# Moving the gate product of a WKV recurrence to GpSimd, dequantizing between its steps, and grouping low-rank matmuls by rows

**Profiler page.** The page is one execution under the profiler, slowest core; times in us unless marked ns, Lnnn a source line. Parts: engine busy times, 40 slices in busy tenths (PEclk is TensorE's granted clock), DMA queues, the critical chain, the costliest instruction groups (busy, mean ns, idle before and its releaser), DMA issues.

```text
span 6100.5 us, 75237 instructions; the slowest of 8 cores (6053.6 to 6100.5 us)
## 1 busy us (share of the span) xinstructions
PE 5699.5 (93%) x27408; PEld 2588.0 (42%) x27408; DVE 1606.3 (26%) x1903; ACT 2172.7 (36%) x3320; POOL 356.8 (6%) x673
## 2 busy tenths in 40 slices
PE   4786989988899999999999999999999999999996
PEld 2442434344343444444444444444444444444443
DVE  4544764838567462210000000000000000000000
ACT  6763645556464633203303213212212222222201
POOL 0001111021110102210000000000000000000000
PEclk9898999999999999999999999999999999999998
DMA  7877878687887969976446446445445545545543
GB/s 224 295 205 243 262 255 279 235 288 237 283 261 258 298 193 326 313 247 195 162 153 196 161 154 197 155 160 192 158 161 183 171 157 176 176 159 163 178 145 131
DMA packets 319047, 1278.90 MB, mean 210 GB/s; under 512 B 38287, under 2 KB 38543, under 8 KB 287824
## 3 DMA queue, kind: packets, MB, share of 16 engines
q1 hardware_dynamic: 246816, 991.09, 49.9%
q0 software_dynamic: 71872, 283.00, 14.6%
HBM read 1115.44 MB, written 167.77 MB: 210 GB/s over the span
## 4 chain that ended last, share of the span: by engine, by line
PE 70%; DMA 15%; issue 6%; ACT 4%; DVE 4%; POOL 1%; DVEq 0%; ACTq 0%; SPq 0%; POOLq 0%
PE pb L640 29%; PE pb L612 28%; DMA qs<-wq 11%; PE pb L572 8%; DMA qs<-wat 2%; PE pb L618 2%; PE pb L592 1%; ACT xt L844 1%; DVE qo L690 1%; ACT yb L911 1%; DMA wh<-wab 1%; DMA x1d<-xs 1%; DVE xs L707 0%; PE pb L552 0%; PE pb L603 0%
## 5 line engine op out<-in xcount | busy, mean ns | idle before, releaser
L612 PE MATMUL pb<-xnh,wh 128*128 128x512 bf16 x8192 | 1862.6, 379 | 6.3 <-DMA wh<-wfb 5.2
L612 PEld LDWEIGHTS pb<-xnh,wh 128*128 128x128 bf16 x8192 | 796.1, 97 | 990.9 <-issue 13.9
L572 PE MATMUL pb<-mxkv,wh 128*128 128x512 bf16 x4096 | 946.3, 393 | 200.1 <-DMA wh<-wab 107.3
L640 PE MATMUL pb<-wh,mxkv 128*128 128x512 bf16 x4096 | 891.6, 379 | 0.0
L572 PEld LDWEIGHTS pb<-mxkv,wh 128*128 128x128 bf16 x4096 | 408.2, 101 | 724.1 <-issue 286.9
L640 PEld LDWEIGHTS pb<-wh,mxkv 128*128 128x128 bf16 x4096 | 400.1, 98 | 481.0 <-issue 3.5
L690 DVE SCALAR_TENSOR_TENSOR qo<-qs,sc 128x1024 bf16<-128x1024 int32 x256 | 312.5, 1224 | 881.1 <-DMA qs<-wq 881.0
L1058 ACT ACTIVATE mxkv<-pb,cv 128x512 bf16<-128x512 f32 x256 | 174.3, 682 | 991.7 <-PE pb L618 991.7
L592 PE MATMUL pb<-wh,gt 128*128 128x512 bf16 x2048 | 469.5, 390 | 49.0 <-ACT xnh L903 34.3
L572 PE MATMUL pb<-mxr,wh 128*128 128x512 bf16 x2048 | 456.6, 384 | 24.5 <-DVE mxr L659 16.8
L831 DVE COPY mxr<-pb 128x512 f32<-128x512 f32 x64 | 41.2, 686 | 1590.0 <-PE pb L646 1590.0
(11 more groups left out here) (100 smaller groups left out, 3807.4 us busy)
## 6 DMA issues: line engine op xcount, KB each, us to landing
wh<-wfb SPq DMA_DIRECT2D x1024, 512.0 KB, 3.9
wh<-wab SPq DMA_DIRECT2D x448, 512.0 KB, 9.6
qs<-wq POOLq DMA_DIRECT2D x256, 512.0 KB, 12.6
xs<-x SPq DMA_DIRECT2D x64, 1024.0 KB, 11.2
wfb<-qo POOLq DMA_DIRECT2D x256, 256.0 KB, 9.5
xs<-x1d SPq DMA_DIRECT2D x64, 1024.0 KB, 6.9
wab<-wh SPq DMA_DIRECT2D x64, 512.0 KB, 9.9
x1d<-xs POOLq DMA_DIRECT2D x32, 1024.0 KB, 6.9
```

The lines of the kernel that those rows point to most:

```text
L572: li = tensor.matmul(bk, WH[n % NR][:, s * TT:(s + 1) * TT], rhs, start=(s == 0), stop=(s == ND - 1))
L612: li = tensor.matmul(bk, WH[n % NR][:, s * TT:(s + 1) * TT], XNB[:, s, :], start=(s == 0), stop=False)
L640: li = tensor.matmul(obk[t], x2tile(s)[:, t * TT:(t + 1) * TT], WH[n % NR][:, k * 512:(k + 1) * 512], start=(s == 0), stop=False)
```

**Old kernel.**

- timed runs: median 6313.33 us (6171.28 to 6610.53, 3 runs)
- the profiled execution: 6102.06 us, span of its slowest core 6100.5 us
- TensorE busy, whole span: 5699.5 us (93%)
- VectorE / ScalarE / GpSimd busy: 1606.3 / 2172.7 / 356.8 us
- up to 2390 us (attention): TensorE busy 2041.9 us
- 2390 to 6100 us (feed-forward): TensorE busy 3657.6 of 3710 us
- one attention block, 1241 to 1504 us: TensorE busy 234.87 of 263 us, VectorE 163.77, ScalarE 146.74, DMA share 0.80, 261 GB/s
- down product, L640 on mxkv: 4096 matmuls, 891.6 us busy

**Computes.**

```python
# x: (2, 16384, 2048); each core: 4096 tokens of 2048
def attn(x, ...):
    last_x = shift(x)                                   # the token before
    k, v, r = ((x*m + last_x*(1-m)) @ W.T for (m, W) in ...)
    sr = sigmoid(r)
    wkv = wkv_scan(exp(time_decay), time_first, k, v)   # linear recurrence over tokens
    return (wkv * sr) @ Wo.T

def ffn(x1, ...):
    w = (q - 7.5) * repeat(scale, 64)                   # both weights are int32 in 0..15
    y1 = x1 @ w_up + b_up + (x1 @ lora_a) @ lora_b      # rank 16, 8192 wide
    y2 = relu(y1) @ w_down + b_down + low-rank part
    return y2

x = x + layernorm(attn(layernorm(x)))
x = x + layernorm(ffn(layernorm(x)))
```

**Modification.** The gate product leaves VectorE's stream for GpSimd's, with its own semaphore. Of the dequantized half units of a block, 7 instead of 9 lie in R and 13 instead of 18 behind it (6 in block 1); eight more lie behind the even steps 0 to 14 of the recurrence, and GpSimd stores and loads them, and the attention's token tiles, between its gates. Four up units share one group of low-rank matmuls, each in its own 32 rows of the array, issued within the first of the four; the small operand is copied to four row groups. Transposes, two token loads and ScalarE's norms come at other units.

```diff
-DQ_R = 9
-DQ_O = 18
+DQ_R = 7
+DQ_O = 13
+DQ_1 = 6
+DQ_AT_K = [0, 2, 4, 6, 8, 10, 12, 14]
-T_AT_O = [3, 5, 9, 13]
+T_AT_O = [1, 5, 9, 13]
...
-        o[b] = min(DQ_O, left)
-        left -= o[b]
+        o[b] = min(DQ_1 if b == 1 else DQ_O, left)
+        left -= o[b] + len(DQ_AT_K)
...
-                put_x(o + 5, ("X", b + 1, 2))
-                put_x(o + 8, ("X", b + 1, 3))
+                put_x(r + 15, ("X", b + 1, 2))
+                put_x(o + 4, ("X", b + 1, 3))
...
+            def gate(n):
+                b, i = divmod(n, ND)
+                z = n % 2
+                gpsimd.wait_ge(a_rec, n + 1)
+                gpsimd.wait_ge(v_num2, n + 1)
+                if i == 0 and b > 0:
+                    gpsimd.wait_ge(w_free, unit[("O", b - 1, ND - 1)] + 1)
+                gpsimd.tensor_mul(GT[:, i * 512:(i + 1) * 512], PV[z], P[z]).then_inc(p_g, 1)
...
-                for t in range(TBT):
-                    token_store("A", b - 1, t, x1d, TBT * (b - 1) + t + 1)
+                for i in range(ND):
+                    if i > 0:
+                        gate(ND * b + i - 1)
+                    if i in (4, 5, 10, 11):
+                        t = (4, 5, 10, 11).index(i)
+                        token_store("A", b - 1, t, x1d, TBT * (b - 1) + t + 1)
+                    if i - 1 in DQ_AT_K:
+                        q_store(u)
+                        q_load(u + NQ)
+                        u += 1
+                gate(ND * b + ND - 1)
...
-                    bk = take(st, 0, a_relu, NH * b + i + 1)
+                    if i % 4 == 0:
+                        ubk = [take(("U", b, i + g), 0, a_relu, NH * b + i + g + 1) for g in range(4)]
                     for s in range(ND):
-                        li = tensor.matmul(bk, WH[n % NR][:, s * TT:(s + 1) * TT], XNB[:, s, :],
-                                           start=(s == 0), stop=False)
+                        li = tensor.matmul(ubk[i % 4], WH[n % NR][:, s * TT:(s + 1) * TT], XNB[:, s, :],
+                                           start=(i % 4 == 0 and s == 0), stop=(i % 4 > 0 and s == ND - 1))
...
-                    tensor.matmul(bk, BUPX[:, i * TT:(i + 1) * TT], L1E, start=False, stop=True).then_inc(pe_u, 1)
+                    if i % 4 == 0:
+                        for g in (1, 2, 3, 0):
+                            r = slice(32 * g, 32 * g + RK)
+                            li = tensor.matmul(ubk[g], BUPX[r, (i + g) * TT:(i + g + 1) * TT], L1E[r, :],
+                                               start=(g > 0), stop=(g == 0), tile_position=(32 * g, 0))
+                        li.then_inc(pe_u, 1)
...
-                vector.tensor_copy(L1E[0:RK, :], pbank(("L1", b))[0:RK, :]).then_inc(v_l1, 1)
+                for g in range(4):
+                    vector.tensor_copy(L1E[32 * g:32 * g + RK, :], pbank(("L1", b))[0:RK, :]).then_inc(v_l1, 1)
...
+                    if b > 0 and i in DQ_AT_K:
+                        dequant()
...
                     if i == 7:
                         n0 = tile_moments(nxt[0])
+                        if b > 0:
+                            tile_norm(nxt[0], n0)
                     if i == 11:
                         n1 = tile_moments(nxt[1])
+                        if b > 0:
+                            tile_norm(nxt[1], n1)
                 if b > 0:
-                    tile_norm(nxt[0], n0)
-                    tile_norm(nxt[1], n1)
-                    evac_o(b - 1, 0)
                     tile_out(nxt[0])
                     tile_norm(nxt[2], tile_moments(nxt[2]))
+                    evac_o(b - 1, 0)
                     tile_out(nxt[1])
+                    tile_norm(nxt[3], tile_moments(nxt[3]))
                     evac_o(b - 1, 1)
                     tile_out(nxt[2])
-                    tile_norm(nxt[3], tile_moments(nxt[3]))
                     evac_o(b - 1, 2)
```

More of the change, by code:

```diff
@@ L274, in build_program @@
         v_num2 = sem("v_num2")
-        v_g = sem("v_g")
+        p_g = sem("p_g")
         v_dq = sem("v_dq")
@@ L486, in token_store @@
                     x_st[xsn[(kind, b, t)] % 2], 16)
+            def gate(n):
[6 more added lines that the diff above has]
+                gpsimd.tensor_mul(GT[:, i * 512:(i + 1) * 512], PV[z], P[z]).then_inc(p_g, 1)
             gpsimd.dma_start(out=AUPB, in_=aup_in).then_inc(lora_in, 16)
             gpsimd.dma_start(out=ADNB, in_=adn_in).then_inc(lora_in, 16)
+            for n in range(ND):
+                gate(n)
             for i in range(ND):
@@ L500, in _ @@
                     u += 1
-                for t in range(TBT):
-                    token_store("A", b - 1, t, x1d, TBT * (b - 1) + t + 1)
-            gpsimd.wait_ge(v_pad, 2)
-            gpsimd.dma_start(out=BUPX[0:RK, :], in_=bupx_in).then_inc(bx_in, 16)
+                for i in range(ND):
[9 more added lines that the diff above has]
+                gate(ND * b + ND - 1)
+            gpsimd.wait_ge(v_pad, 1)
+            for g in range(4):
+                gpsimd.dma_start(out=BUPX[32 * g:32 * g + RK, :], in_=bupx_in).then_inc(bx_in, 16)
             gpsimd.dma_start(out=BDNX[0:RK + 1, :], in_=bdnx_in).then_inc(bx_in, 16)
@@ L589, in _ @@
                         if e2 == 0:
-                            tensor.wait_ge(v_g, ND * b + s + 1)
+                            tensor.wait_ge(p_g, ND * b + s + 1)
                         for t in range(TBT):
@@ L600, in _ @@
                     tensor.wait_ge(v_set, 5)
-                    bk = take(st, 0, v_l1, b + 1)[0:RK, :]
+                    bk = take(st, 0, v_l1, 4 * (b + 1))[0:RK, :]
                     for s in range(ND):
@@ L609, in _ @@
                     wait_unit(tensor, n)
-                    bk = take(st, 0, a_relu, NH * b + i + 1)
+                    if i % 4 == 0:
+                        ubk = [take(("U", b, i + g), 0, a_relu, NH * b + i + g + 1) for g in range(4)]
                     for s in range(ND):
-                        li = tensor.matmul(bk, WH[n % NR][:, s * TT:(s + 1) * TT], XNB[:, s, :],
-                                           start=(s == 0), stop=False)
+                        li = tensor.matmul(ubk[i % 4], WH[n % NR][:, s * TT:(s + 1) * TT], XNB[:, s, :],
+                                           start=(i % 4 == 0 and s == 0), stop=(i % 4 > 0 and s == ND - 1))
                     li.then_inc(w_free, 1)
                     if i == 0:
-                        tensor.wait_ge(v_l1, b + 1)
-                        tensor.wait_ge(bx_in, 80)
-                    tensor.matmul(bk, BUPX[:, i * TT:(i + 1) * TT], L1E, start=False, stop=True).then_inc(pe_u, 1)
+                        tensor.wait_ge(v_l1, 4 * (b + 1))
+                        tensor.wait_ge(bx_in, 128)
+                    if i % 4 == 0:
[4 more added lines that the diff above has]
+                        li.then_inc(pe_u, 1)
                 elif kind == "L2":
@@ L692, in dequant @@
                                             -7.5, sc, ALU.add, ALU.mult).then_inc(v_dq, 1)
[L694 to L701, removed]
             def residual(kind, b, t, n):
@@ L733, in _ @@
             for b in range(nb):
-                if b > 0:
-                    gate(ND * b - 1)
                 k = 0
@@ L773, in _ @@
                                               ALU.mult, ALU.add).then_inc(v_sca, 1)
-                    if i > 0:
-                        gate(n - 1)
                     vector.wait_ge(v_scb, n + 1)
@@ L791, in _ @@
                         residual("A", b - 1, t, TBT * (b - 1) + t + 1)
-            gate(ND * nb - 1)
+                    if b > 0 and i in DQ_AT_K:
+                        dequant()
             vector.wait_ge(a_cout, ND * nb)
-            vector.wait_ge(v_g, ND * nb)
-            vector.memset(BUPX, 0.0).then_inc(v_pad, 1)
+            vector.wait_ge(p_g, ND * nb)
             vector.memset(BDNX, 0.0).then_inc(v_pad, 1)
@@ L800, in _ @@
                 if b > 0:
-                    vector.wait_ge(pe_u, NH * b)
-                vector.tensor_copy(L1E[0:RK, :], pbank(("L1", b))[0:RK, :]).then_inc(v_l1, 1)
+                    vector.wait_ge(pe_u, NH // 4 * b)
+                for g in range(4):
+                    vector.tensor_copy(L1E[32 * g:32 * g + RK, :], pbank(("L1", b))[0:RK, :]).then_inc(v_l1, 1)
                 if b == 0:
@@ L1017, in _ @@
                     if n >= 2:
-                        scalar.wait_ge(v_g, n - 1)
+                        scalar.wait_ge(p_g, n - 1)
                     scalar.activation(out=P[z], in_=pbank(("K", b, i)), func=AF.Exp).then_inc(a_k, 1)
@@ L1054, in _ @@
                 for i in range(NH):
-                    scalar.wait_ge(pe_u, NH * b + i + 1)
+                    if i % 4 == 0:
+                        scalar.wait_ge(pe_u, NH // 4 * b + i // 4 + 1)
+                    else:
+                        scalar.wait_ge(w_free, unit[("U", b, i)] + 1)
                     if b == 0 and i == 32:
```

**Outcome.** The kernel now needs 3.1% less time.

| | before | after |
|---|---|---|
| timed runs, median | 6242.31 us (6117.23 to 6610.53, 4 runs) | 5929.26 us (5926.37 to 6467.16, 4 runs) |
| the profiled execution | 6102.06 us | 5926.37 us |
| ratio, after to before | | 0.9687, 95% interval 0.9619 to 0.9755 |

What follows compares the result with a forecast made beforehand. The prediction took TensorE to bound the kernel: 6102 - 78 (grouping) - 126 (attention) = 5898 us for a profiled execution, raised to 5950 us for timed runs, range 5840 to 6140; faster by over 2% 0.87.

Steps and rivals of the forecast that it cites:

- The attention gives 18 us in each of seven blocks, 126 us: Attention blocks: TensorE gets back 18 us of waits and slower matmuls in each of 7 blocks, 126 us.
- half of 35 us a block: Attention block: 263 us against about 226 us of products leaves some 35 us; DMA, 80% busy, lets perhaps half through.
- Seven fewer dequants ahead of it start the recurrence some 30 us sooner: Attention block: seven fewer dequantized half units, 4.3 us each with load waits, start the recurrence some 30 us sooner.
- The path that this was to shorten: Attention: TensorE's late waits hang on recurrence, residual, token store, then blocked weight loads; an earlier recurrence shortens them.
- The steps of the recurrence stay about as long: Recurrence on VectorE: eight dequants between steps cost 9.8 us, the leaving gate frees 10.7 us; steps stay about as long.
- The grouping by rows gives 78 us: Feed-forward: 512 low-rank matmuls, 111 us at 0.218 each, take 33 us grouped at 0.065 each: 78 us less.
- Timed runs lie some 50 us above the profiled execution: Whole kernel: timed runs lie above the profiled execution (lowest 6171 against 6102), so 5898 us was raised to 5950.
- The strongest way to the other side: Recurrence: a slow GpSimd gate lengthens each of 112 steps by 3 us, 258 us more, about 6360 us; slower 0.05.

**Why the prediction was right.**

It forecast 5950 us (5840 to 6140) and faster by over 2%; the kernel takes 5929 us, ratio 0.9687 (0.9619 to 0.9755).

**The main cause.** More than two thirds of the gain (124.8 of 175.7 us in the profiles) come in the attention part, from where VectorE dequantizes. Before, 27 half units a block (18 in block 1) stood ahead of the recurrence, and VectorE waited for the load of most of them; TensorE ran out of places for K and V results and then of weights, whose queue stood behind the token stores. Seven fewer there (12 fewer in block 1) and eight between the recurrence's steps start it 15 to 20 us instead of 40 to 44 us after the block's first K product. With this alone moved in the kernel before, it took 5957 to 5964 us instead of 6101 to 6124 (ratio 0.9756, 0.973 to 0.9782), TensorE's waits for the recurrence, 58.6 us before, were gone, and the weight queue's waits for token stores fell from 299.2 to 145.0 us. With this alone put back in the changed kernel, it took 6130 to 6152 us, the waits for the recurrence were there again with 161 us, and those for the stores with 308.7. The grouped low-rank matmuls give the rest: the part from the first up product of the feed-forward on takes 3775.8 us instead of 3826.7, and 3827.2 again with the grouping undone.

**Point by point.**

- *The attention gives 18 us in each of seven blocks, 126 us.* The sum held: 124.8 us in the profiles. Its spread did not: block 1, where 12 dequants left, went from 294 to 249 us from one first K product to the next, 45 us, and the five blocks behind it gave 11 to 18 us each. The forecast took half of 35 us a block by judgement, not by a row, so its nearness is partly luck. Only part of the 124.8 us are waits: in the stretch from 490 us on, TensorE's idle time fell by 103.7 us and its busy time by 26.8 us at a granted clock that rose from 0.95 to 0.97.
- *Seven fewer dequants ahead of it start the recurrence some 30 us sooner.* Near: 23 to 27 us in four blocks, each beginning of the recurrence counted from the block's first K product. The path that this was to shorten (residual, token store, weight loads) is the one that got shorter.
- *The steps of the recurrence stay about as long, since the gate frees 10.7 us a block and eight dequants cost 9.8.* This failed. From one product with V to the next took (924.3 - 828.1)/13 = 7.40 us before and (1116.0 - 1012.5)/13 = 7.96 us after. The gate frees almost nothing on balance: while GpSimd runs it, VectorE's scans take longer, 1.55 us in the mean instead of 1.27, or 9 us a block. With the gate back on VectorE the scans returned to 1.26 and 1.28 us and the time stayed, 5932 and 5953 us.
- *The grouping by rows gives 78 us, at the 0.065 us a matmul of the other low-rank product, which is grouped by columns.* Mis-sized. It gave 0.42 us a group of four, 54 us by this price and 51 us in the whole part. Four matmuls went from 4 x 0.218 = 0.87 us to 0.45 us, 0.11 us each.
- *Timed runs lie some 50 us above the profiled execution.* They do not: 5926 to 5930 us against 5926.4. The forecast added 52 us for this, too much by all of it, and took off 27 us too much for the grouping (78 for 51) and 1 us for the attention: the errors cancel by half and leave the forecast 24 us too high. That it came so near is in part luck.
- *The strongest way to the other side, a gate slow enough to hold the recurrence's two buffers, 3 us a step.* Its premise was half right: the gate took 1.9 us on GpSimd instead of 0.67, and slowed the scans. But a step grew by 0.6 us, not 3, and the earlier start covered it: TensorE no longer waits for the recurrence at all.
- *The new order of transposes, token loads and norms* had no term of its own. It brings nothing that shows: with it undone the kernel took 5928 and 5931 us. It replaces 44.1 us of waits in O by 42.5 us at the transposes, and it delays VectorE's mixing by 13 us a block. Where the dequants were still ahead of the recurrence, the new order cost some 56 us (ratios to the kernel before of 1.0033 with it and 0.9942 without, on two chips); behind the moved dequants it is covered by slack: with the order undone there, VectorE's product with V waited 102.0 us for TensorE, and 10.8 us with it.

**What stays open.** In the changed kernel TensorE still waits 56.9 us for attention weights, with DMA busy 0.89 of that stretch. The queue of these loads still waits 216.0 us for token stores there, against 145.0 us with the dequants alone moved, and that kernel ended the attention 17.3 us sooner; so the gate, the new order or both seem to take back some of the gain. With the gate alone put back the queue waited 211.5 us, with the order alone put back 192.8, and the time stayed; which part costs what is not shown, and the runs come from two chips, whose means for the kernel before differ by 10 us. What a shortage of bandwidth adds was not tried, nor were fewer dequants ahead and the eight between the steps by themselves. Nor was the move of the dequants with the grouping and nothing else, which by 6112 - 150 - 54 would come to about 5910 us, an estimate from runs of each.

**What to carry to other kernels.**

Work that waits for its own transfers should not stand as a lump ahead of a chain that another engine needs; spread between the chain's steps it costs little more than its busy time (at most 3.6 to 5.8 us of waits a block here), and the chain starts earlier, here by 23 to 27 us. Judge a filler by the slack of the engine at that place: the same new order, earlier norms among it, cost some 56 us where VectorE was late and nothing that shows where it was not. Before offloading a product to another engine, look whether the two can work at once; here 10.7 us a block left VectorE and 9 came back as slower scans.

**What the runs showed of the hardware.**

VectorE's scans take longer beside a product on GpSimd: 1.55 us in the mean, against 1.26 and 1.28 with that product back on VectorE. One gate of the changed kernel, in the order of time on GpSimd:

```profile
1024.60 1.27 POOL L497 TENSOR_TENSOR gt<-wkv 128x512 bf16<-128x512 f32 x1 [3.50 <-DVE wkv L802]
```

and VectorE at the same time:

```profile
1024.97 1.99 DVE L787 TENSOR_TENSOR_SCAN wkv<-lam,wkv 128x512 f32<-128x512 f32 x1
1026.88 1.25 DVE L790 TENSOR_TENSOR_SCAN wkv<-lam,wkv 128x512 f32<-128x512 f32 x1
```

The scan that began during the gate took 1.99 us, the next one, of the same size, 1.25: the extra 0.7 us is near the 0.9 us for which the gate was still running. The gate itself took 1.26 us at least and 1.85 in the median, so it seems to be held up in turn; no run had it beside an idle VectorE.

The Trainium skill, on the page "SBUF — State Buffer", section "SBUF: two separate sides", says that the port pair which GpSimd shares with VectorE is locked for a whole instruction, by a GpSimd operation or (against one that reads SBUF) by a VectorE operation with two SBUF inputs, whichever starts first, and that the other engine blocks. The scans here, with the factor and the data both in SBUF beside a gate that reads SBUF, agree with that by their extra 0.7 us.

The row groups of this kernel gain less than its column groups: 0.11 us a matmul in groups of four by rows among full-size matmuls, 0.065 us in an unbroken run of 64 by columns. The Trainium skill's page "TensorEngine Tiling (Array Packing)", under "Theoretical Speedup", gives up to 4 times for a small dimension of at most 32; this kernel's groups reached 0.87/0.45 = 1.9 times. Whether the changes from full to grouped matmuls and back cost the difference was not measured by itself.
